# Bias product on GpSimd, and a new order of small VectorE and TensorE work, in an attention and mixture-of-experts kernel

### What is the reference?

```python
def _channel_attention(qm, km, vm, scale):      # 4 heads of 32 channels
    scores = jnp.einsum('bhdn,bhen->bhde', qh, kh) * scale
    attn = jax.nn.softmax(scores, axis=-1)
    out = jnp.einsum('bhde,bhen->bhdn', attn, vh)
...
att = (_channel_attention(q * wqg + bqg, k * wkg + bkg, v * wvg + bvg, scale)
       + _channel_attention(q * wql + bql, k * wkl + bkl, v * wvl + bvl, scale))
x = x + 2.0 * att * wp + bp                     # q = layernorm(x), k = v = context
...
probs = softmax(layernorm(x) @ router_w.T)      # top 2 of 8 experts, gates not renormalised
out   = sum over the 2 experts of gate * (w2 @ (gelu(wg @ x + wg_b) * (w1 @ x + w1_b)) + w2_b)
x = x + out
```

### What does the change do?

- GpSimd instead of VectorE multiplies `t2`, and VectorE waits for it only before the addition. `bq_sum`, `wp2` and `rwc` are made later on VectorE, the router's row sum (`RWSUM`) later on TensorE.
- TensorE's filler of each half goes ahead of its context sums.
- The experts of tiles 0 and 1 are both found by the first, small comparison; tile 1's weights are staged from that, ahead of the comparison for all tiles. The row list `src_i` comes ahead of the first selection matrix. ScalarE copies tile 0's down weights ahead of the tokens.
- The target list `dst_i` is made in the loop at tile 0, with one instruction less; the late token numbers are made behind the loop.
- The sums of the late gates are made before the result of tile 20, the gates after it. Of the four identity matmuls of the residual, three go ahead of the late matmuls.

```diff
@@ gpsimd
             for g in range(GN):
+                pool.wait_ge(qsum_done, 2 * (g + 1))
+                pool.tensor_tensor(t2[:, g], qsum[:, :, g * GB:(g + 1) * GB].unsqueeze(3).to_broadcast([D, 2, GB, HD]),
+                                   row[:, 1].unsqueeze(2).to_broadcast([D, 2, GB, HD]), ALU.mult).then_inc(bias_done, 1)
...
@@ scalar
             sc.copy(ws[:, 0, 0:UP], w_all[:, e, 0:UP]).then_inc(staged_up, 1)
+            sc.copy(ws[:, 0, UP:W3], w_all[:, e, UP:W3]).then_inc(staged_down, 1)
             transposed(0)
-            sc.copy(ws[:, 0, UP:W3], w_all[:, e, UP:W3]).then_inc(staged_down, 1)
...
@@ vector
-                after(k)
-                v.tensor_tensor(t2[:, g], qsum[:, :, g * GB:(g + 1) * GB].unsqueeze(3).to_broadcast([D, 2, GB, HD]),
-                                by_head(row[:, 1]), ALU.mult)
                 after(last[g])
                 last[g] = mark(v.tensor_tensor(s[:, g], s[:, g], by_head(row[:, 0]), ALU.mult))
-            both(lambda g: v.tensor_tensor(s[:, g], s[:, g], t2[:, g], ALU.add))
+            for g in range(GN):
+                after(last[g])
+                v.wait_ge(bias_done, g + 1)
+                last[g] = mark(v.tensor_tensor(s[:, g], s[:, g], t2[:, g], ALU.add))
...
-            k = mark(v.tensor_scalar(cmp_0[:], past[:], 0.0, None, ALU.is_equal))
+            k = mark(v.tensor_tensor(cmp_0[:], tile_no[:, 0:2].unsqueeze(2).to_broadcast([P, 2, E]),
+                                     past[:].unsqueeze(1).to_broadcast([P, 2, E]), ALU.is_ge))
...
-            step(v.tensor_tensor(lane_first[:], in_first[:, 0:B], in_first[:, B:K * B], ALU.add))
-            picks(0)
+            a = mark(v.tensor_tensor(lane_first[:], in_first[:, 0:B], in_first[:, B:K * B], ALU.add))
             v.wait_ge(inv_ps, 1)
             r = mark(v.tensor_scalar(row_i[:], INV, 1.0, 0.0, ALU.subtract, ALU.max))
             after(r)
             v.tensor_scalar(src_i[:], row_i[:], 1, None, ALU.logical_shift_right).then_inc(src_done, 1)
-            for i in range(1, B // 2):
+            after(a)
+            for i in range(B // 2):
                 picks(i)
...
+            v.wait_ge(first_expert, 1)
+            stage(1, nc.values_load(expert_0[0:1, 1:2], engines=(v.engine,), min_val=0, max_val=E - 1,
+                                    skip_runtime_bounds_check_because="at most E - 1, as 2048 pairs fill 16 tiles"))
             step(v.tensor_tensor(cmp_t[:], tile_no[:].unsqueeze(2).to_broadcast([P, T, E]),
...
-            v.wait_ge(experts_done, 1)
-            stage(1, expert_of(v, 1))
-            k = mark(v.scalar_tensor_tensor(out=pad[:], in0=INV, scalar=0.0, in1=pad_row[:], op0=ALU.is_equal, op1=ALU.mult))
-            after(k)
-            k = mark(v.scalar_tensor_tensor(out=pad[:], in0=INV, scalar=-1.0, in1=pad[:], op0=ALU.add, op1=ALU.add))
-            after(k)
-            v.tensor_copy(dst_i[:], pad[:]).then_inc(dst_done, 1)
-            v.wait_ge(dst_done, 1)
-            step(v.tensor_scalar(late_i[:], dst_i[:, SENT:T], 1, None, ALU.logical_shift_right))
-            v.tensor_copy(late_tok[:], late_i[:])
+            def targets():
+                step(v.scalar_tensor_tensor(out=pad[:], in0=INV, scalar=0.0, in1=pad_row[:], op0=ALU.is_equal, op1=ALU.mult))
+                v.scalar_tensor_tensor(out=dst_i[:], in0=INV, scalar=-1.0, in1=pad[:], op0=ALU.add,
+                                       op1=ALU.add).then_inc(dst_done, 1)
...
                     stage(t + 2, es[t + 2])
+                if t == 0:
+                    targets()
+                if t == SENT:
+                    late_sums()
                 if t >= 1:
                     results(t - 1)
                 if t == SENT:
                     late_gates()
+            late_tokens()
             for j in range(LATE):
                 late_ones(j)
@@ tensor
             for g in range(GN):
+                warm(6 - 4 * g, 6)
                 ctx_sums(g)
-                warm(6 - 4 * g, 6)
                 pe.wait_ge(c33_done, g + 1)
...
+            for b in (2, 3, 6):
+                pe.matmul(SUM[b // 2][:, b % 2, :], ident[:], x1[:, b, :], start=True, stop=False)
             for j in range(LATE):
                 for i in range(4):
                     late(j, i)
-            for i in (1, 3):
-                for b in (2 * i, 2 * i + 1):
-                    pe.matmul(SUM[i][:, b % 2, :], ident[:], x1[:, b, :], start=False, stop=False)
+            pe.matmul(SUM[3][:, 1, :], ident[:], x1[:, 7, :], start=False, stop=False)
```

More of the change, by code:

```diff
@@ L158, in program @@
         pick = sb("pick", [P, B, P])
-        cmp_0 = sb("cmp_0", [P, E])
-        expert_0 = sb("expert_0", [P, 1], I32)
+        cmp_0 = sb("cmp_0", [P, 2, E])
+        expert_0 = sb("expert_0", [P, 2], I32)
         lane_lhs = sb("lane_lhs", [P, K * B // LG, P, LG], F16)
@@ L224, in program @@
         xn_dve = sem("xn_dve"); xn_act = sem("xn_act")
-        g_ps = sem("g_ps"); c33_done = sem("c33_done")
+        g_ps = sem("g_ps"); qsum_done = sem("qsum_done"); bias_done = sem("bias_done"); c33_done = sem("c33_done")
         s_done = sem("s_done"); exp_done = sem("exp_done"); attn_done = sem("attn_done")
@@ L244, in program @@
         cleared = [sem(f"cleared{j}") for j in range(LATE)]
-        late_one_done = sem("late_one_done"); late_ps = sem("late_ps"); base_done = sem("base_done")
+        late_one_done = sem("late_one_done"); late_sum_done = sem("late_sum_done"); late_ps = sem("late_ps"); base_done = sem("base_done")
         diag_done = sem("diag_done"); summed = sem("summed"); half_done = sem("half_done")
@@ L566, in _ @@
                 variance(g)
[L568 to L572, removed]
             for g in range(GN):
@@ L586, in over @@
                 return a[:, g].unsqueeze(2).to_broadcast([D, 2 * GB, HD])
+            v.wait_ge(small_in, 16)
+            v.tensor_scalar(bq_sum[:], col[:, 2:4], float(P), None, ALU.mult).then_inc(factors, 1)
+            v.tensor_scalar(wp2[:], col[:, 4:5], 2.0, None, ALU.mult).then_inc(factors, 1)
             v.wait_ge(factors, 2)
@@ L592, in _ @@
                 for m in range(2):
-                    k = mark(v.tensor_scalar(part(qsum[:, m], g), G[g][:, :, HD], col[:, m:m + 1], bq_sum[:, m:m + 1],
-                                             ALU.mult, ALU.add))
+                    v.tensor_scalar(part(qsum[:, m], g), G[g][:, :, HD], col[:, m:m + 1], bq_sum[:, m:m + 1],
+                                    ALU.mult, ALU.add).then_inc(qsum_done, 1)
                 v.wait_ge(bc_done, 2 * (g + 1))
@@ L609, in _ @@
                 v.tensor_tensor(flat(s, g), flat(s, g), over(smax, g), ALU.subtract).then_inc(s_done, 1)
+            v.wait_ge(rw_ps, 1)
+            v.scalar_tensor_tensor(out=rwc[:], in0=RWSUM, scalar=-1.0 / D, in1=rw, op0=ALU.mult, op1=ALU.add).then_inc(rwc_done, 1)
             def total(g):
@@ L746, in _, with stage @@
             v.tensor_scalar(src_i[:], row_i[:], 1, None, ALU.logical_shift_right).then_inc(src_done, 1)
-            for i in range(1, B // 2):
+            after(a)
+            for i in range(B // 2):
                 picks(i)
+            def stage(t, e):
+                v.tensor_copy(ws[:, t % SLOTS, :], w_all[:, e, :]).then_inc(staged, 1)
+            for e in range(E):
+                v.wait_ge(w_in[e], 16)
+            v.wait_ge(first_expert, 1)
+            stage(1, nc.values_load(expert_0[0:1, 1:2], engines=(v.engine,), min_val=0, max_val=E - 1,
+                                    skip_runtime_bounds_check_because="at most E - 1, as 2048 pairs fill 16 tiles"))
             step(v.tensor_tensor(cmp_t[:], tile_no[:].unsqueeze(2).to_broadcast([P, T, E]),
@@ L752, in _ @@
             v.tensor_scalar(expert_i[:, 0:T], expert[:], E - 1.0, None, ALU.min).then_inc(experts_done, 1)
-            def stage(t, e):
-                v.tensor_copy(ws[:, t % SLOTS, :], w_all[:, e, :]).then_inc(staged, 1)
-            for e in range(E):
-                v.wait_ge(w_in[e], 16)
-            v.wait_ge(experts_done, 1)
-            stage(1, expert_of(v, 1))
-            k = mark(v.scalar_tensor_tensor(out=pad[:], in0=INV, scalar=0.0, in1=pad_row[:], op0=ALU.is_equal, op1=ALU.mult))
-            after(k)
-            k = mark(v.scalar_tensor_tensor(out=pad[:], in0=INV, scalar=-1.0, in1=pad[:], op0=ALU.add, op1=ALU.add))
-            after(k)
-            v.tensor_copy(dst_i[:], pad[:]).then_inc(dst_done, 1)
-            v.wait_ge(dst_done, 1)
-            step(v.tensor_scalar(late_i[:], dst_i[:, SENT:T], 1, None, ALU.logical_shift_right))
-            v.tensor_copy(late_tok[:], late_i[:])
+            def targets():
+                step(v.scalar_tensor_tensor(out=pad[:], in0=INV, scalar=0.0, in1=pad_row[:], op0=ALU.is_equal, op1=ALU.mult))
+                v.scalar_tensor_tensor(out=dst_i[:], in0=INV, scalar=-1.0, in1=pad[:], op0=ALU.add,
+                                       op1=ALU.add).then_inc(dst_done, 1)
             def results(t):
```

(27 more changed lines are left out.)

### Where does the old version spend its time?

How to read it: one execution, slowest core, us unless ns; L and a number is a source line. 1 busy time by engine, 2 the same in 40 slices (tenths; PEclk the granted TensorE clock), 3 DMA queues, 4 the chain that set the end, 5 groups by cost and what they waited for, 6 DMA issues and landing times.

```text
span 112.3 us, 2707 instructions
## 1 busy us (share of the span) xinstructions
PE 103.5 (92%) x886; PEld 90.0 (80%) x886; DVE 92.3 (82%) x307; ACT 60.5 (54%) x165; POOL 60.2 (54%) x76
## 2 busy tenths in 40 slices
PE   6979997996989599999999999999999999988990
PEld 2335845982537599999999999999999999987990
DVE  5788996649896898999999999899999999968580
ACT  0519625569606656666666666666666666550541
POOL 7870000047007773778777777777777777730000
DMA  2999999950501121021112122122113331113824
GB/s 67 274 346 419 425 415 425 417 243 5 198 6 25 53 48 29 23 54 48 51 48 54 48 48 48 51 54 48 48 48 48 54 51 47 47 50 66 290 70 140
DMA packets 6992, 13.84 MB, mean 123 GB/s; under 512 B 1137, under 2 KB 4338, under 8 KB 6978
## 3 DMA queue, kind: packets, MB, share of 16 engines
q1 hardware_dynamic: 4016, 9.50, 22.7%
q0 software_dynamic: 1440, 3.04, 11.3%
q10 hardware_dynamic: 1522, 1.12, 3.4%
HBM read 11.08 MB, written 2.59 MB: 122 GB/s over the span
## 4 chain that ended last, share of the span: by engine, by line
PE 71%; DVE 16%; DMA 5%; issue 3%; ACT 1%; DVEq 1%; SPq 1%
PE ps L996 19%; PE ps L984 18%; PE ps L980 17%; DMA cc<-ctxn 5%; PE ps L906 3%; PE ps L1016 3%; PE ps L855 3%; PE ps L967 2%; PE ps L1032 2%; PE ps L920 2%; DVE pick L730 1%; DVE lane_lhs L682 1%; DVE ws L756 1%; DVE s L597 1%; PE ps L913 1%
## 5 line engine op out<-in xcount | busy, mean ns | idle before, releaser
L469 ACT ACTIVATE act<-ps,ws 128x128 f32<-128x128 f32 x92 | 33.8, 368 | 24.0 <-PE ps L980 20.4
L984 PE MATMUL ps<-xT,ws 128*128 128x128 f32 x184 | 35.9, 277 | 1.5 <-DVE hT L809 1.5
L809 DVE SCALAR_TENSOR_TENSOR hT<-ps,ws,act 128x128 f32<-128x128 f32 x92 | 31.2, 350 | 6.1 <-ACT act L469 0.9
L980 PE MATMUL ps<-xT,ws 128*128 128x128 f32 x184 | 35.6, 275 | 0.2 <-ACT xT L450 0.2
L354 POOL DMA_INDIRECT xg<-tokens_dram,src_i x22 | 23.3, 1061 | 13.0 <-DVE src_i L746 6.6
L359 POOL DMA_INDIRECT results_dram<-y,dst_i x21 | 24.8, 1183 | 8.9 <-issue 5.5
L984 PEld LDWEIGHTS ps<-xT,ws 128*128 128x128 f32 x184 | 27.9, 192 | 2.1 <-DVE hT L809 2.1
L980 PEld LDWEIGHTS ps<-xT,ws 128*128 128x128 f32 x184 | 27.9, 192 | 0.6 <-issue 0.6
L996 PE MATMUL ps<-ws,hT 128*128 128x128 f32 x184 | 24.4, 276 | 0.4 <-DVE y L776 0.4
L756 DVE COPY ws<-w_all 128x1672 f32 x22 | 22.8, 1035 | 0.9 <-DVE expert_i L752 0.9
L996 PEld LDWEIGHTS ps<-ws,hT 128*128 128x128 f32 x184 | 22.4, 192 | 0.6 <-DVE y L776 0.6
(11 more groups left out here) (156 smaller groups left out, 107.0 us busy)
## 6 DMA issues: line engine op xcount, KB each, us to landing
w_all<-wpack SPq DMA_DIRECT2D x8, 836.0 KB, 13.5
tokens_dram<-xn SPq DMA_DIRECT2D x2, 272.0 KB, 2.2
cc<-ctxn SPq DMA_DIRECT2D x2, 256.0 KB, 5.8
cc<-ctxT SPq DMA_DIRECT2D x1, 512.0 KB, 6.7
cc<-results_dram SPq DMA_DIRECT2D x2, 256.0 KB, 4.7
cc<-results_dram ACTq DMA_DIRECT2D x2, 256.0 KB, 5.0
xg<-tokens_dram,src_i POOLq DMA_INDIRECT x22, 2.9
results_dram<-y,dst_i POOLq DMA_INDIRECT x21, 2.5
```

What stands on the lines that cost most here:

```text
L469: sc.activation(act[:, t % 2, c, :], gate_of(FC * t + c), ACT.Gelu, bias=ws[:, t % SLOTS, 2 * F + c:2 * F + c + 1]).then_inc(act_done, 1)
L809: v.scalar_tensor_tensor(out=hT[:, t % 2, c, :], in0=up_of(FC * t + c), scalar=ws[:, t % SLOTS, 2 * F + FC + c:2 * F + FC + c + 1], in1=ac ...
L980: pe.matmul(gate_of(k), ws[:, w, c * P:(c + 1) * P], xT[:, q, :], start=True, stop=True).then_inc(gate_ps, 1)
L984: pe.matmul(up_of(k), ws[:, w, F + c * P:F + (c + 1) * P], xT[:, q, :], start=True, stop=True).then_inc(up_ps, 1)
```

### How fast was the old version?

| | before |
|---|---|
| median of 3 runs | 113.73 us (113.49 to 113.81) |
| the profiled execution | 114.04 us |
| its span | 112.3 us |
| PE busy | 103.5 us (92%) |
| DVE busy | 92.3 us (82%) |
| ACT busy | 60.5 us (54%) |
| POOL busy | 60.2 us (54%) |
| granted TensorE clock | 1.00 |

### What did the forecast say?

TensorE, never resting in the long expert loop, sets the kernel's end; gains come only from its waits around that loop. Attention 0.45 + head 0.2 + tail 0.3 = 0.95 us, from 113.73 to 112.8 us; range 112.2 to 113.4.

### What happened to the run time?

About level: a run takes 0.43% less time than it did.

| | before | after |
|---|---|---|
| median of 12 runs each | 113.48 us | 113.16 us |
| ratio after / before | | 0.9957 (95% interval 0.9939 to 0.9974) |
| the profiled execution | 114.04 us | 112.90 us |
| its span | 112.3 us | 111.2 us |
| PE busy | 103.5 us (92%) | 103.0 us (93%) |

Three of the 12 runs after lie near 114.5 us, at a granted clock of 1.00, from a cause that no run shows; they are left out of the ratio but not of the median, and with all 12 runs the means are 113.34 after and 113.47 before, a gain of 0.12 us only. The ratio is a gain of 0.43%, 0.49 us (0.0043 x 113.48), with 0.30 to 0.69 us by the interval. The two spans differ by 1.1 us, more than twice that. That has to be accounted for as well.

A forecast was written before the change was run, and what follows sets the result against it.

The forecast's parts named there:

- the attention: Before the expert loop: of the bias product's 0.66 us, 0.45 us counted as gain after limits and delays.
- the filler ahead of the context sums: Attention: it delays the context sums and ScalarE's normalisation by about 0.3 us.
- The bias product: Attention: GpSimd takes it off VectorE's chain, 0.33 us per half, 0.66 us for both.
- TensorE's own work behind the products: Attention: TensorE has only 0.36 and 0.32 us of idle time before the attention matmuls, which limits the gain.
- The head of the loop: Loop start: tile 1's expert known early, register load partly hidden, late tokens gone, target list moved; net gain 0.2 us.
- the picks start later: Head of the loop: the picks also start later, counted within the net 0.2 us gain.
- The tail: Last tile: with the sums ahead, TensorE's 0.34 us wait for its first hT vanishes; gain 0.3 us.
- the late tokens behind the loop: Tail: they stand before the late selection, but three identity matmuls fill TensorE meanwhile, so nothing is lost.

### Why was the prediction half right?

The prediction said 0.95 us faster, 112.8 us. The kernel got faster, but by 0.49 us, about half of that, and from other places than the forecast had it. What is missing was lost mainly at the start of the attention, where the filler ahead of the context sums alone costs 0.62 us.

**Main cause of the measured gain.** TensorE's stall in the last tile is gone. With the sums of the late gates made ahead of a result for which VectorE waits anyway, the stretch from the last tile's first gate matmul to the next down matmul fell from 2.39 to 1.79 us. That part alone, on the kernel before, gave a ratio of 0.9967 (0.9944 to 0.9990), or 0.37 us, and in its trace 0.54 of the 0.62 us that the whole change saves inside the loop. The rest of the account, each from one trace of before that is typical in time (113.4 us) to the trace after: the attention 0.25 us later, attention matmuls to first down matmul 0.29 us shorter, first to last down matmul 0.62 us shorter, 0.66 us in all at the last down matmul, 0.5 us in the span.

**The step that failed: the attention.** The forecast counted 0.45 us of gain there: 0.66 us for the bias product on GpSimd, less what the filler ahead of the context sums costs, which would delay what follows "by about 0.3 us" only. With that order alone (the router's row sum moved with it) the kernel before became slower by 0.62 us (ratio 1.0055, 1.0029 to 1.0081), and with the filler put back in the changed kernel the ratio improved from 0.9957 to 0.9924 (0.9897 to 0.9951). The size is off if one trace is taken for all: the one at hand showed the context in use at 7.44 us, and in a second trace of the same kernel it was in use at 6.81 us. Fillers that TensorE still had to do until 7.5 us look almost free against the first number and cost 0.7 us against the second. The cost differs between executions: in one trace, of the kernel with the first selection matrix put back ahead of the row list, TensorE was done with the same 20 fillers by 6.8 us, and the sums started at 6.75. The new order may also be what makes the runs scatter. Runs above 114.3 us came only from the three kernels that have it (3 of 12 after, 2 of 12 with the first selection matrix put back ahead of the row list, 4 of 12 with the order alone), and none from the kernel before, from the tail's part or the bias product alone, or from the 6 runs with the filler put back; no trace of such a run was kept, so their cause stays open.

**The bias product** was expected to take 0.66 us off VectorE's chain. It took off 0.41 us, in four traces of each kind alike (8.62 to 8.63 us from the query sum to the attention matmuls with the product on VectorE, 8.21 to 8.22 with it on GpSimd). Each product started the next instruction 0.33 us later, but it was independent work between two dependent instructions. Without it the key scale starts 0.63 us after the scores' last pair began, where the independent product had started after 0.51 us; so 0.12 us of each product's time had been hiding a wait, for the end of the scores' pair: with the product alone on GpSimd the key scale starts 0.04 us after that end (10.82 against 10.18 + 0.60 us), where the product on VectorE had started 0.09 us ahead of it (10.16 against 9.65 + 0.60). TensorE's own work behind the products, named as the limit, was not it: TensorE still waited 0.17 us for ScalarE's block copy. Alone, the product on GpSimd gave 0.28 us (ratio 0.9975, 0.9959 to 0.9991). So product and order together cost time, 0.25 us at the attention matmuls in the trace, instead of the forecast 0.45 us of gain.

**The head of the loop** was forecast at 0.2 us and gave 0.29 by the traces; no run had this part alone. The mechanism was right: tile 0's first hT started 1.17 us earlier (37.02 against 38.19 us), yet TensorE's wait only moved to tile 1's first hT, behind the weight copy and the target list, and shrank from 1.18 to 0.68 us. That the picks start later was also right: with the first selection matrix put back ahead of the row list, tile 0 reached TensorE 0.22 us sooner and the first down matmul came 0.23 us sooner. The earlier row list brought no earlier gather: counted from the matmuls of the pair places, the first gather began 0.27 us earlier (2.09 instead of 2.36 us) but was through its issue 0.43 us later (4.19 instead of 3.76), as it took 2.10 us beside the weight copy instead of 1.40.

**The tail** was forecast at 0.3 us and gave twice that, in mechanism as said. The size was read from the idle column (0.34 us). That column counts from the modelled end of the previous matmul pair, shown as 0.39 us long while pairs follow each other every 0.22 us. The distance from the tile's first gate matmul to the next down matmul, 2.39 us, against 1.79 in the tile before it, which has no stall (95.05 to 96.84), gives 0.60 us. That the late tokens behind the loop would cost nothing was right: from the last down matmul to the first matmul with the gates' diagonal it is 5.46 us in both traces.

The range 112.2 to 113.4 us held in part by luck, since the tail's excess of 0.3 us made up for part of the 0.7 us that the attention fell short. What the run times show is that the tail and the product gain and that the order costs; these times are uncertain by 0.2 to 0.3 us each and do not add up exactly. It was not tried whether the deferred `bq_sum` and `wp2`, which now stand right in front of the query sum (9.37 against 9.26 us where the context came early), cost the 0.11 us that they seem to.

### What carries over to other kernels?

Before a filler goes ahead of real work, ask when that work's data can arrive at the earliest, not when it arrived in one trace: a second trace of the unchanged kernel, compared at the same few points, tells how far the inputs scatter. Read a TensorE stall from the distances between starts against an undisturbed repetition, not from the idle column. And an instruction taken off a chain of dependent ones is worth less than its duration where it covered a wait of that chain (here 0.2 of 0.33 us).

### What did the runs show of the hardware that was not expected?

**TensorE's pace at the start changes at different moments in different executions.** All kernels begin with the same filler, 512 columns each. In the timeline of after, the weight loads of these stand 0.43 us apart until 5.27 us, and then merge into a run of 9 in 1.83 us:

```profile
4.43 0.15 PEld L872 LDWEIGHTS ps<-ones_bf 128*128 128x128 bf16 x1 [0.28 <-issue]
4.86 0.15 PEld L872 LDWEIGHTS ps<-ones_bf 128*128 128x128 bf16 x1 [0.28 <-issue]
5.27 1.83 PEld L872 LDWEIGHTS ps<-ones_bf 128*128 128x128 bf16 x9 [0.26 <-issue]
```

In the kernel with the first selection matrix ahead, the turn is at 3.58 us:

```profile
3.15 0.15 PEld L872 LDWEIGHTS ps<-ones_bf 128*128 128x128 bf16 x1 [0.28 <-issue]
3.58 2.75 PEld L872 LDWEIGHTS ps<-ones_bf 128*128 128x128 bf16 x13 [0.28 <-issue]
```

The pace goes from 0.43 to about 0.21 us per filler, for 512 columns the pace of 1.2 and of 2.4 GHz, the lower and the upper clock level, after TensorE had done nothing but filler since 1.04 us; the granted-clock column shows 1.00 in this stretch all the same, so here the distances have to be read. The two traces of before turned at about 5.3 and 6.1 us. So the end of 20 fillers scatters (6.8 and 7.6 us in two of the traces), and whoever puts them ahead of the first needed matmul puts that scatter on the path. The Trainium skill, in TensorE: Matmul & The Clock Gate, What's actually happening, says that the activity window behind this clock runs freely and does not start anew with a kernel, so that the moment of the change differs between runs; these traces agree (3.58, 5.27 and about 6.1 us).

**GpSimd's gather is held up while VectorE copies weights.** The first gather's issue took 1.40 us in the second trace of before and 2.10 in after, where the weight copy of 1.02 us fell on it. A later one took 0.94 us with no weight copy beside it (35.76 in after), and the one at 38.26 us took 1.56, with a copy of 1.02 us from 38.68 us. The Trainium skill, SBUF — State Buffer, SBUF: two separate sides, describes this: while VectorE copies fp32 within SBUF it holds the port pair that it shares with GpSimd, and GpSimd can't write descriptors. The trace agrees, as both of these gathers ended right behind the copy (35.46 after 35.33 us, 39.82 after 39.70). GpSimd's bias products, which overlap VectorE's scale products for about 0.15 us, took 0.61 and 0.62 us.
